# Decoder on one core: split peaks in rows 48 to 50 of the query stack, scores over 48 and 51 rows

## The chip, the cores and the metric

The kernel runs on one core of a Trainium2 chip. The metric is the device time in microseconds (us) of one execution, the median over several runs. A profile of one execution gives the rows below: PE is TensorE (PEld its weight loads), DVE is VectorE, ACT is ScalarE, POOL is GpSimd, SP is SyncE. PEclk is the clock that TensorE was granted, as a share of 2.4 GHz; it has two levels, 1.0 and 0.5.

## The reference

`x` is [8, 256, 128] in fp32: 8 batches of 256 tokens. Six layers follow one another, each as `x = x + layer(layernorm(x))`. Two of the three that matter here, cut down:

```python
def xattn(query, key, value, mask, Wq, bq, ..., Wo, bo):       # layer 2 (mask), layer 5 (causal, no biases)
    q, k, v = proj(query), proj(key), proj(value)              # 16 heads of 8
    q = q * cos + rotate_half(q) * sin; k = k * cos + rotate_half(k) * sin
    scores = where(mask, einsum('bhqd,bhkd->bhqk', q, k) / sqrt(8), -1e9)
    return einsum('bhqk,bhkd->bhqd', softmax(scores), v) @ Wo.T + bo
def attn(inputs, qkv_kernel, qkv_bias):                        # layer 4: causal, 16 heads of 8, no rotation
    ...
```

Layer 1 is an attention within segments of 64 tokens (16 heads of 64), layer 3 a mixture of 8 experts, layer 6 a feed-forward with ternary weights and a short convolution.

## The kernel before, in words

`decoder` calls one function a stage: `prepare` (weights, tables, fills), `segment_attention`, `attention_group` for layer 2 (names `cross0_...`, shown as `cross`), `expert_layer`, `attention_group` again for layers 4 and 5 together (names `self_...`), and `ternary_layer`. Each engine's program is written out by hand; engines meet at semaphores only.

In `attention_group` a head has 8 numbers, which bf16 alone would round too much. So q and k are each split into three bf16 parts, and six products of parts are stacked along the contraction: rows 0 to 47 of `q_stack` and `k_stack` hold six blocks of 8 rows (`PAIRS`). Each batch is a step, and a step computes the scores twice.

- "max" (L1230 to L1241): scores with queries on the partitions, over rows 0 to 95, of which rows 48 to 95 of `q_stack` are zero. DVE takes each query's peak from them (L1120 in layers 4 and 5, L1124 in layer 2).
- "parts" and "rows": DVE splits the peaks into three bf16 parts (L1147), PE transposes them (L1246), ACT copies them (L1042) and its DMA puts them into rows 96 to 98 of `q_stack` (L1044).
- "exp" (L1247 to L1270): scores with keys on the partitions, over all 128 rows. Rows 96 to 98 meet a -1 in `k_stack`, so the product comes out with its peak already taken off, and ACT applies the exponential (L1049). "pv" (L1289) multiplies with the values, in four groups of 32 output columns.

A unit is one bank of 512 fp32 columns. In layers 4 and 5 a step has 12 max units and 12 exp units, and each begins with a matmul that writes the causal mask (L1234, L1264: identity times mask, 128 rows), followed by four score matmuls of 128 columns (L1240, L1267). In layer 2 a step has 16 max units of two matmuls of 256 columns without a mask matmul (DVE adds the mask), and 16 exp units of a mask matmul (L1257) and two of 256 columns (L1259). 8 steps make layer 2, and 16 make layers 4 and 5.

The order is a table of slots (`schedule`): a step has 16 slots, and work of neighbouring steps is interleaved in them, the same on every engine. So a max unit of one step stands between exp units, transposes and projections of other steps. Max units have two banks (`p1`), exp units three (`p2`).

Rows that are never written later get their value once: DVE fills rows 32 to 127 of `q_stack` with zeros in `prepare` (L284, L285), POOL fills rows 32 to 127 of `k_stack` with -1 at the end of `segment_attention` (L524), which lends that memory for its own values until then.

Of the kernel before, what the change touches and what calls it, by code (L numbers as in the profile page):

```python
# [10 lines left out]
F32, F32R, BF16, I32, U8 = (mybir.dt.float32, mybir.dt.float32r, mybir.dt.bfloat16, mybir.dt.int32, mybir.dt.uint8)  # L11
# [17 lines left out]
TWO_MINUS_ONES = float(np.array([0xBF80BF80], np.uint32).view(np.float32)[0])  # L29
# [54 lines left out]
def prepare(nc, ctx, chip, a):  # L84
# [52 lines left out]
    with ExitStack() as tmp:  # L137
# [62 lines left out]
        with nc.Block() as block:  # L200
# [74 lines left out]
            def _(dve):  # L275
# [5 lines left out]
                    dve.wait_ge(dve_chain, chain[0])  # L281

                dve.memset(q_stack[32:64].bitcast(F32), 0.0)  # L284
                dve.memset(q_stack[64:128].bitcast(F32), 0.0)  # L285
                dve.memset(values[:, :, :, :, 8:9], 1.0)
                dve.memset(values[:, :, :, :, 9:32], 0.0)
                dve.wait_ge(loaded, everything)
# [34 lines left out]
                for n, src in enumerate((raw_w1[:].rearrange("p c d -> p (c d)"), raw_w2[:])):  # L323
                    link(dve.tensor_scalar(tern[:, n, :], src, size_inv[:, n:n + 1], ROUND, ALU.mult, ALU.add))
                    link(dve.tensor_scalar(tern[:, n, :], tern[:, n, :], ROUND, 1.0, ALU.subtract, ALU.min))
                    ins = dve.tensor_scalar(tern[:, n, :], tern[:, n, :], -1.0, None, ALU.max)
# [36 lines left out]
def segment_attention(nc, chip):  # L363
# [60 lines left out]
    with ExitStack() as ctx:  # L424
# [58 lines left out]
        keys_filled = sem("keys_filled")  # L483
# [3 lines left out]
        with nc.Block() as block:  # L487
# [12 lines left out]
            @block.gpsimd  # L500
            def _(pool):
                pool.wait_ge(stats_ready, 1)
                pool.tensor_tensor(rstd[:], var_eps[:], chip["minus_half"][:, 0:TILES], ALU.pow).then_inc(rstd_ready, 1)

                def do(what, n, s):
                    if what == "chunk":

                        (which, c), m, r, b = chunk_list[n], PROJ["chunk", n], n % RING, s[1] % 2
                        pool.wait_ge(proj_free[m % 2], after(s, NPROJ, m // 2 + 2))
                        pool.tensor_tensor(swapped[:, r, :], swapped[:, r, :], chip["seg_sin"], ALU.mult).then_inc(sin_ready, 1)  # L510
                        pool.wait_ge(sin_ready, after(s, NCH, n + 1))
                        if n == 0 and not at_start(s):

                            pool.wait_ge(scores_free, after((s[0], s[1] - 1), NU, 2))
                        dst = q[:, b, c, :].rearrange("p (s t) -> p s t", t=SEG) if which == "q" else k[:, b, c, :, 0:SEG]
                        pool.tensor_tensor(dst, term[:, r, :].rearrange("p (s t) -> p s t", t=SEG),
                                           swapped[:, r, :].rearrange("p (s t) -> p s t", t=SEG), ALU.add).then_inc(term_used, 1)

                run(pool, do)

                pool.wait_ge(pv_full, (STEPS - 1) * NP)
                pool.wait_ge(term_used, STEPS * NCH)
                for i, (lo, hi) in enumerate(((32, 64), (64, 128))):
                    pool.memset(chip["k_stack"][lo:hi].bitcast(F32), TWO_MINUS_ONES).then_inc(keys_filled, 1)  # L524
                    pool.wait_ge(keys_filled, i + 1)

            @block.scalar
            def _(act):
# [184 lines left out]
def attention_group(nc, chip, layers):  # L713
# [109 lines left out]
    with ExitStack() as ctx:  # L823
# [83 lines left out]

        def heads_of(stack, p, h, lo, n):

            return stack[:, p, h, lo:lo + n]  # L910

        with nc.Block() as block:

# [80 lines left out]
            def _(act):  # L994

                def do(what, n, s, u):
# [25 lines left out]
                    elif what == "hi":  # L1022
                        if s >= 2:

                            of = (q_in, k_in)[n]
                            act.wait_ge(of[(s - 2) % TURN], after_turn(s - 2, STACK_DMAS, STACK_DMAS))
                        act.wait_ge(full_ready, after(s, 2, n + 1))
                        act.activation(part[:, r, 0, n, :], full[:, n, :], ACT.Copy).then_inc(hi_ready, 1)
                    elif what == "mid":
                        act.wait_ge(rest_ready, after(s, 2, n + 1))  # L1030
                        act.activation(part[:, r, 1, n, :], rest[:, n, :], ACT.Copy).then_inc(mid_ready, 1)
                    elif what == "v_rows":
                        act.wait_ge(misc_full, u + 1)
                        src = misc_of(u)[:, 0:SEQ].rearrange("p (k e g d) -> p k g e d", k=2, e=4, g=4)
                        for k in range(2):
                            act.activation(values[:, b, k, :, 0:8].rearrange("p (g e) d -> p g e d", g=4), src[:, k], ACT.Copy)\
                               .then_inc(values_ready, 1)
                        act.wait_ge(values_ready, after(s, 2, 2))
                        act.sem_inc(misc_free[u % 2], 1)
                    elif what == "rows":  # L1040
                        act.wait_ge(misc_full, u + 1)
                        act.activation(peak_rows[:, b, :], misc_of(u)[:, 0:128].bitcast(BF16)[0:48, :], ACT.Copy).then_inc(misc_free[u % 2], 1)  # L1042
                        act.wait_ge(*freed(u))
                        act.dma_start(q_stack[96:99, b, :, :], peak_rows[:, b, :]).then_inc(peak_in[b], 16)  # L1044
                    elif what == "exp":
                        unit = after(s, NEXP, n)
                        act.wait_ge(probs_free, after(s, NEXP, n + 1))
                        act.wait_ge(exp_full, after(s, NEXP, n + 1))
                        act.activation(probs[:, unit % RING, :], p2[unit % BANKS][:], ACT.Exp,  # L1049
                                       scale=w["scale"]).then_inc(exp_done, 1)  # L1050
                    elif what == "drain":
                        act.wait_ge(probs_free, after(s, NEXP, (n + 1) * HALF + RING))
                        act.activation(o_cols[:, n, :], pv[:], ACT.Copy).then_inc(pv_free, 1)
                    elif what == "oT":
                        act.wait_ge(misc_full, u + 1)
                        if own_kv:
                            if s >= TURN:
                                act.wait_ge(y_in[b], after_turn(s, Y_DMAS, 0))
                            act.activation(oT[:, b, :].rearrange("p (j q r) -> p q j r", j=16, q=2),
                                           misc_of(u)[:, 0:SEQ].rearrange("p (q j r) -> p q j r", q=2, j=16), ACT.Copy).then_inc(misc_free[u % 2], 1)  # L1060
                        else:
                            act.activation(oT[:, b, :], misc_of(u)[:, 0:SEQ], ACT.Copy).then_inc(misc_free[u % 2], 1)
# [113 lines left out]
            def _(pe):  # L1176
                mm = nc.tensor.matmul

                def do(what, n, s, u):
# [41 lines left out]
                    elif what == "max":  # L1221
# [11 lines left out]
                        if causal:  # L1233
                            mm(heads[:, :, keys - 128:keys], ident_b[:], w["tri_q"][:, 0:nh, :], start=True, stop=False)  # L1234
                        for i in range(nh):
                            lhs = heads_of(q_stack, b, h0 + i, 128 * qh, 128)[0:96]

                            wide = 128 if causal else keys
                            for k0 in range(0, keys, wide):
                                ins = mm(heads[:, i, k0:k0 + wide], lhs, heads_of(k_stack, b, h0 + i, k0, wide)[0:96],  # L1240
                                         start=(not causal and i == 0), stop=(i == nh - 1 and k0 + wide == keys))  # L1241
                        ins.then_inc(max_full, 1)
                    elif what == "rows":
# [742 lines left out]
```

## Time and profile before

| | |
|---|---|
| median of 3 runs | 1332.78 us (1329.97 to 1334.55) |
| the profiled execution's own time | 1331.63 us |
| its span, first to last instruction | 1329.8 us |
| mean granted clock of TensorE | 0.909 |
| PE, DVE, ACT, POOL busy | 1076.0, 858.8, 673.3, 484.4 us |

Busy times overlap. A PE record lasts longer than the engine needs until the next one may start, so how close matmuls follow each other is read from their starts.

### The profile page before, as it was taken

The page shows a single profiled execution, that of the slowest core. Times are in us where ns is not written, and L with a number is a line of the kernel's source. Part 1 is how long each engine was busy: PE and PEld are TensorE (multiplying, and loading weights), DVE is VectorE, ACT ScalarE, POOL GpSimd, SP SyncE. Part 2 cuts the span into 40 slices and gives each one's busy share as a digit, 9 for nine tenths or more (in the row PEclk, how much of TensorE's full clock was granted, in tenths as well). Part 3 has the DMA queues.
Part 4 walks back from the last instruction along what each step waited for, and adds up shares of the span by engine and source line. Part 5 has one row for each costly group of instructions (what it writes and reads, how often), then busy time and mean ns, then how long its engine had stood idle before and what let it go on. Part 6 is the DMA issues. An engine that isn't in the chain of part 4 may idle for free. (4 is left out here: it accounts for less than half of the span.)

```text
span 1329.8 us, 26469 instructions
## 1 busy us (share of the span) xinstructions
PE 1076.0 (81%) x9145; PEld 723.4 (54%) x9145; DVE 858.8 (65%) x2545; ACT 673.3 (51%) x1608; POOL 484.4 (36%) x632
## 2 busy tenths in 40 slices
PE   2379999999549999844999999379898899992783
PEld 2247677677425665523666666246565566661342
DVE  7646666665258787366666666388887666636565
ACT  1136666667215555535788787135554555551221
POOL 0256777778045242032211112444444443401000
PEclk9969999999769999966999999579999999995967
DMA  3500000000143231031000000433453323400001
GB/s 104 81 1 2 2 0 0 0 0 2 35 46 47 30 50 27 2 92 35 1 0 0 0 0 1 73 48 49 48 61 39 53 41 40 50 3 1 0 0 32
DMA packets 65147, 36.43 MB, mean 27 GB/s; under 512 B 31073, under 2 KB 59672, under 8 KB 64920
## 3 DMA queue, kind: packets, MB, share of 16 engines
q1 hardware_dynamic: 56912, 25.03, 10.9%
q0 software_dynamic: 6912, 9.52, 6.6%
q8 instruction: 58, 0.95, 0.3%
q10 hardware_dynamic: 1224, 0.59, 0.2%
q14 instruction: 41, 0.34, 0.1%
HBM read 12.43 MB, written 1.05 MB: 10 GB/s over the span
## 5 line engine op out<-in xcount | busy, mean ns | idle before, releaser
L1049 ACT ACTIVATE self_probs<-self_scores_exp 128x512 f32<-128x512 f32 x192 | 113.7, 596 | 99.1 <-PE self_scores_exp L1267 92.1
L1120 DVE TENSOR_REDUCE self_peak<-self_scores_max 128x2 f32<-128x512 f32 (+1 forms) x192 | 130.7, 686 | 35.3 <-PE self_scores_max L1240 33.9
L1620 DVE TENSOR_TENSOR moe_h_low<-moe_h,moe_h_high 128x512 fp32r<-128x512 f32 x128 | 88.1, 688 | 75.3 <-ACT moe_h_high L1608 74.8
L510 POOL TENSOR_TENSOR seg_swapped<-seg_swapped,table 128x256 f32<-128x256 f32 x128 | 99.3, 776 | 69.8 <-DVE seg_swapped L616 69.7
L558 ACT ACTIVATE seg_probs<-seg_scores,seg_neg_peak 128x80 f32<-128x80 f32 x256 | 80.4, 327 | 85.1 <-DVE seg_neg_peak L619 85.1
L1124 DVE CUSTOM_DVE_ANT_0 cross_unused<-cross_scores_max,mask_q 128x256 bf16<-128x256 f32 x256 | 93.5, 419 | 21.2 <-PE cross_scores_max L1240 21.0
L1605 ACT ACTIVATE moe_h<-moe_h,b 128x512 f32<-128x512 f32 x128 | 84.7, 662 | 37.5 <-PE moe_h L1652 32.4
L1049 ACT ACTIVATE cross_probs<-cross_scores_exp 128x512 f32<-128x512 f32 x128 | 73.9, 596 | 58.0 <-PE cross_scores_exp L1259 57.2
L664 PE MATMUL seg_proj<-seg_xs,seg_w_qkv 128*128 128x256 f32 x256 | 92.6, 451 | 6.8 <-ACT seg_xs L542 5.7
L1597 POOL TENSOR_TENSOR moe_acc<-moe_scaled,moe_acc 128x512 f32<-128x512 f32 x28 | 36.0, 1287 | 144.3 <-DVE moe_scaled L1630 144.3
L1608 ACT ACTIVATE moe_h_high<-moe_h 128x512 fp32r<-128x512 f32 x128 | 76.7, 599 | 4.2
L1240 PE MATMUL self_scores_max<-k_stack,q_stack 96*128 96x128 bf16 x768 | 78.0, 226 | 0.0
L1267 PE MATMUL self_scores_exp<-q_stack,k_stack 128*128 128x128 bf16 x768 | 74.4, 219 | 0.0
L1289 PE MATMUL self_pv<-self_probs,values 128*32 128x256 f32 (+1 forms) x1024 | 68.3, 339 | 1.0 <-ACT self_probs L1049 1.0
L1240 PEld LDWEIGHTS self_scores_max<-k_stack,q_stack 96*128 96x128 bf16 x768 | 61.9, 101 | 11.4 <-issue 1.9
L1267 PEld LDWEIGHTS self_scores_exp<-q_stack,k_stack 128*128 128x128 bf16 x768 | 59.3, 98 | 10.3 <-issue 0.3
L615 DVE TENSOR_TENSOR seg_term<-seg_proj,table 128x256 f32<-128x256 f32 x128 | 53.0, 414 | 17.4 <-PE seg_proj L664 13.8
L1240 PE MATMUL cross_scores_max<-k_stack,q_stack 96*128 96x256 bf16 x256 | 48.9, 287 | 15.1 <-DVE cross_peak L1124 9.4
L1652 PE MATMUL moe_h<-moe_xT_high,moe_w_high 128*128 (+1 forms) x128 | 54.1, 423 | 6.2 <-PEq L1401 1.6
L616 DVE STREAM_SHUFFLE seg_swapped<-seg_proj 128x256 f32<-128x256 f32 x128 | 56.4, 440 | 0.0
L664 PEld LDWEIGHTS seg_proj<-seg_xs,seg_w_qkv 128*128 128x128 f32 x256 | 42.5, 207 | 23.4 <-DVE seg_swapped L616 10.9
L619 DVE TENSOR_REDUCE seg_neg_peak<-seg_scores 128x4 f32<-128x320 f32 x64 | 30.9, 483 | 37.5 <-PE seg_scores L677 37.5
(399 smaller groups left out, 2797.8 us busy)
## 6 DMA issues: line engine op xcount, KB each, us to landing
moe_raw<-in_L_ffn_W SPq DMA_DIRECT2D x16, 256.0 KB, 3.1
q_stack<-cross_part SPq DMA_DIRECT2D x48, 64.0 KB
k_stack<-cross_part POOLq DMA_DIRECT2D x48, 64.0 KB, 4.9
self_stages<-self_part SPq DMA_DIRECT2D x48, 64.0 KB
self_stages<-self_part POOLq DMA_DIRECT2D x48, 64.0 KB, 5.0
q_stack<-self_part SPq DMA_DIRECT2D x48, 64.0 KB
k_stack<-self_part POOLq DMA_DIRECT2D x48, 64.0 KB, 4.9
self_yT<-self_oT SPq DMA_DIRECT2D x128, 8.0 KB
```

Source lines behind the costliest of these rows:

```text
L510: pool.tensor_tensor(swapped[:, r, :], swapped[:, r, :], chip["seg_sin"], ALU.mult).then_inc(sin_ready, 1)
L558: ins = act.activation(probs[:, r, i, :], scores[n % 2][:, A_KEYS * i:A_KEYS * i + A_KEYS], ACT.Exp, bias=neg_peak[:, r, i:i + 1], accum_o ...
L664: ins = mm(proj[m % 2][:, 0:SEQ], w_qkv[:, at:at + 128], xs[:, b, :], start=True, stop=True)
L1049: act.activation(probs[:, unit % RING, :], p2[unit % BANKS][:], ACT.Exp, scale=w["scale"]).then_inc(exp_done, 1)
L1120: dve.reduce_max(peak[:, b, qh, h:h + nh], p1[n % 2][:].rearrange("p (h k) -> p h k", h=nh), AX.X)\
L1124: ins = dve.tensor_tensor_reduce(unused[:, (2 * n + i) % 4, :], p1[n % 2][:, SEQ * i:SEQ * i + SEQ], w["mask_q"][:, qh, 0:SEQ], 1.0, -3.0e ...
L1240: ins = mm(heads[:, i, k0:k0 + wide], lhs, heads_of(k_stack, b, h0 + i, k0, wide)[0:96], start=(not causal and i == 0), stop=(i == nh - 1 ...
L1267: ins = mm(out[:, i, q0:q0 + 128], heads_of(k_stack, b, h0 + i, 128 * kh, 128), heads_of(q_stack, b, h0 + i, 128 * kh + q0, 128), start=Fa ...
L1289: ins = mm(pv[32 * i:32 * i + 32, c + q0:c + 256], values[:, b, k2, 4 * g + i, :], src, start=(k2 == 0), stop=(k2 == 1))
L1605: act.activation(h_ps[s % RING][:], h_ps[s % RING][:], ACT.Gelu, bias=chip["b1"][:, s:s + 1]).then_inc(gelu_ready, 1)
L1608: act.activation(h_part[0][:, s % RING, :], h_ps[s % RING][:], ACT.Copy).then_inc(h_high, 1)
L1620: dve.tensor_tensor(h_part[1][:, s % RING, :], h_ps[s % RING][:], h_part[0][:, s % RING, :], ALU.subtract).then_inc(h_low, 1)
```

## The change

The peaks go to rows 48 to 50 of `q_stack`, directly behind the six blocks. The max scores contract rows 0 to 47 in place of 0 to 95, the exp scores rows 0 to 50 in place of 0 to 127. The fill of `q_stack` goes, and that of `k_stack` shrinks from two instructions to one.

```diff
@@ prepare, DVE
-                dve.memset(q_stack[32:64].bitcast(F32), 0.0)
-                dve.memset(q_stack[64:128].bitcast(F32), 0.0)
                 dve.memset(values[:, :, :, :, 8:9], 1.0)
@@ segment_attention, POOL
                 pool.wait_ge(term_used, STEPS * NCH)
-                for i, (lo, hi) in enumerate(((32, 64), (64, 128))):
-                    pool.memset(chip["k_stack"][lo:hi].bitcast(F32), TWO_MINUS_ONES).then_inc(keys_filled, 1)
-                    pool.wait_ge(keys_filled, i + 1)
+                pool.memset(chip["k_stack"][32:64].bitcast(F32), TWO_MINUS_ONES).then_inc(keys_filled, 1)
+                pool.wait_ge(keys_filled, 1)
@@ attention_group
         def heads_of(stack, p, h, lo, n):
-            return stack[:, p, h, lo:lo + n]
+            return stack[0:51, p, h, lo:lo + n]
@@ attention_group, ACT, "rows"
-                        act.dma_start(q_stack[96:99, b, :, :], peak_rows[:, b, :]).then_inc(peak_in[b], 16)
+                        act.dma_start(q_stack[48:51, b, :, :], peak_rows[:, b, :]).then_inc(peak_in[b], 16)
@@ attention_group, PE, "max"
-                            lhs = heads_of(q_stack, b, h0 + i, 128 * qh, 128)[0:96]
+                            lhs = heads_of(q_stack, b, h0 + i, 128 * qh, 128)[0:48]
...
-                                ins = mm(heads[:, i, k0:k0 + wide], lhs, heads_of(k_stack, b, h0 + i, k0, wide)[0:96],
+                                ins = mm(heads[:, i, k0:k0 + wide], lhs, heads_of(k_stack, b, h0 + i, k0, wide)[0:48],
```

Mask matmuls and projections stay 128x128, "pv" 128x32, the transposes of the peaks 128x64, the bias rows (L1315) and the transposes of `v_half` (L1219) 32x128. Counted along PE's order, neighbours with unlike tiles are:

| | before | after | new: into 64x128 | new: from 64x128 to 128x128 |
|---|---|---|---|---|
| layer 2 | 111 | 365 | 138 | 116 |
| layers 4 and 5 | 330 | 1010 | 384 | 296 |

Of the 412 new ones from 64x128 to 128x128, 202 lead to an fp32 matmul (a projection, values, output or transpose), the others to a bf16 mask.

## Rows read from the trace of the kernel before

**Rows 1.** The page: busy us by engine, granted clock in 40 slices.

```profile
PE 1076.0 (81%) x9145; PEld 723.4 (54%) x9145; DVE 858.8 (65%) x2545; ACT 673.3 (51%) x1608; POOL 484.4 (36%) x632
...
PEclk9969999999769999966999999579999999995967
```

**Rows 2.** Stretches: window, its us, each engine's busy us, clock, DMA.

```profile
101.70:340.60 238.90, 231.35 (x2745) 166.83 (x2741) 155.01 (x520) 159.67 (x635) 174.63 (x220) 1.00 0.00 1
402.00:560.00 158.00, 149.26 (x1279) 91.01 (x1282) 111.93 (x592) 91.28 (x183) 48.75 (x76) 1.00 0.26 33
905.00:1195.00 290.00, 268.63 (x3132) 182.47 (x3134) 206.01 (x526) 156.15 (x327) 110.38 (x160) 1.00 0.36 43
```

**Rows 3.** PE's waits from 905 to 1195 us: total, times, longest.

```profile
PE self_misc L1246 <- DVE self_peak_part L1147: 7.4, 7, 2.4
...
PE self_misc L1193 <- DVE self_xn L1098: 3.2, 3, 1.6
PE self_misc L1211 <- ACT self_xT L1005: 2.3, 4, 0.6
```

**Rows 4.** PE's waits from 405 to 560 us.

```profile
PE cross_scores_max L1240 <- DVE cross_peak L1124: 4.4, 14, 0.4
```

**Rows 5.** PE in order of time, 1009.35 to 1010.9: start, us, engine, line.

```profile
1009.52 0.39 PE L1267 MATMUL self_scores_exp<-q_stack,k_stack 128*128 128x128 bf16 x4
1009.74 0.27 PE L1234 MATMUL self_scores_max<-head_tri_q_mask,ident_b 128*128 128x256 bf16 x1
1009.85 0.39 PE L1240 MATMUL self_scores_max<-k_stack,q_stack 96*128 96x128 bf16 x4
1010.17 0.42 PE L1289 MATMUL self_pv<-self_probs,values 128*32 128x128 f32 x8
1010.53 0.28 PE L1264 MATMUL self_scores_exp<-head_tri_k_mask,ident_b 128*128 128x256 bf16 x1
1010.65 0.39 PE L1267 MATMUL self_scores_exp<-q_stack,k_stack 128*128 128x128 bf16 x4
```

**Rows 6.** PE in order of time, 1079.4 to 1081.6.

```profile
1079.65 0.44 PE L1314 MATMUL self_misc<-cross_w_out,self_oT 128*128 128x128 f32 x2
1080.02 0.48 PE L1315 MATMUL self_misc<-cross_out_bias,ones 1*128 1x128 f32 x2
1080.44 0.49 PE L1314 MATMUL self_misc<-cross_w_out,self_oT 128*128 128x128 f32 x2
```

**Rows 7.** PE in order of time, 202.0 to 204.2.

```profile
202.07 0.31 PE L672 MATMUL seg_scores<-seg_mask_b,ident_b 128*128 128x320 bf16 x1
202.31 0.77 PE L677 MATMUL seg_scores<-seg_k,seg_q 64*64 64x80 f32 x16
203.01 0.70 PE L664 MATMUL seg_proj<-seg_xs,seg_w_qkv 128*128 128x256 f32 x2
203.55 0.60 PE L685 MATMUL seg_pT<-table,seg_probs 128*80 128x128 f32 x4
203.98 0.38 PE L664 MATMUL seg_proj<-seg_xs,seg_w_qkv 128*128 128x256 f32 x1
```

**Rows 8.** Groups by line and shape: busy us, mean ns of one, idle before.

```profile
L1240 PEld LDWEIGHTS self_scores_max<-k_stack,q_stack 96*128 96x128 bf16 x768 | 61.9, 101 | 11.4 <-issue 1.9
L1267 PEld LDWEIGHTS self_scores_exp<-q_stack,k_stack 128*128 128x128 bf16 x768 | 59.3, 98 | 10.3 <-issue 0.3
L677 PEld LDWEIGHTS seg_scores<-seg_k,seg_q 64*64 64x64 f32 x1024 | 41.4, 139 | 16.6 <-issue 12.4
```

**Rows 9.** All engines in order of time: the fills, and what follows them.

```profile
8.57 5.18 DVE L285 MEMSET q_stack<- 64x6144 f32 x1 [1.32 <-issue]
18.60 0.23 DVE L289 CAST ident_b<-table 128x128 bf16<-128x128 f32 x1 [2.30 <-DMA cross_out_bias<-in_L_xattn_wo_b]
319.32 10.49 POOL L524 MEMSET k_stack<- 32x6144 f32 x2
352.14 0.71 POOL L958 TENSOR_TENSOR cross_rstd<-cross_var_eps,minus_half 128x2 f32<-128x2 f32 x1 [22.33 <-DVE cross_var_eps L1092]
```

## The prediction

> **What bounds the kernel now.** I read the page first, then the stretches, then who waits. The page shows a PE that is busy for 81% of a span of 1329.8 us, and its clock row a full clock over long runs of slices with dips between stages [rows 1]. The chain that ended last reaches back only a few us, so the bound is read stage by stage. The stretches show it for the two places that the change touches [rows 2]. In layer 2, from 402 to 560 us, PE is busy 149.3 of 158 us and the next engine, DVE, 111.9. In layers 4 and 5, from 905 to 1195 us, PE is busy 268.6 of 290 us and DVE 206.0. So in both PE sets the pace, at the full clock (1.00, which is 2.4 GHz), and what is added to PE's time there is added to the kernel, except for what falls into PE's own waits. Those are short: 21.4 us of recorded idle time in the later stretch and 8.7 in the earlier.
>
> The waits say what ends this idle time. In layers 4 and 5 the largest is the transpose of the peaks, 7.4 us in seven waits for DVE [rows 3]; in layer 2 it is the max units, 4.4 us in 14 waits for DVE to empty a bank [rows 4].
>
> **What the change can save.** Nothing that I can find on PE. A score matmul of 128 columns starts 0.055 us after the one before it: four of L1267 take 0.22 us from 1009.52 to 1009.74, with 128 rows, and the mask of 256 columns takes 0.11 [rows 5]. So time goes with columns. The rows change nothing where they can be compared: a weight load of 96 rows takes 101 ns and one of 128 rows 98, and both lie under running matmuls, since the matmuls keep their 0.055 us [rows 5, 8].
>
> The fills save nothing either. DVE's two zero fills take 5.2 us each (one row stands for both), but DVE stands 2.3 us later waiting for input DMAs until 18.60 us [rows 9]; without the fills it waits that much longer. POOL's fill ends at 329.8 us, and POOL's next work comes at 352.14 after 22.3 us of waiting for DVE [rows 9]; a fill half as long only lengthens that wait. If that cover were gone, the prices would be 10.4 and 5.2 us. The DMA of the peaks keeps its size, its queue and its place; I cost it at nothing.
>
> **What it adds: changes of the array's tile.** The score matmuls now sit in a 64x128 tile between neighbours in 128x128. What a change of tile costs, the trace shows in three places.
>
> First, columns. The four L1240 start at 1009.85 and should be through at 1010.07; "pv", which has 32 output columns, starts at 1010.17 [rows 5]. That is 0.10 us of nothing, while the step from L1267 to the mask L1234, both 128x128, has none. After the way back, the mask L1264 holds its follower for 0.12 us, where 0.11 is its stream: 0.01 more, since its weights could not be loaded ahead. So a change costs about 0.11 us where bf16 matmuls follow.
>
> Second, rows alone. L1314 (128 rows) and L1315 (1 row, a 32x128 tile) alternate with equal columns. A matmul in fp32 shows as two passes, and a pass of 128 columns takes 0.108 us where nothing interrupts: four L685 in 0.43 us, from 203.55 to 203.98 [rows 7]. Two passes should take 0.215 us; the steps are 0.37 into the one row and 0.42 back out of it [rows 6], so 0.155 and 0.205 us more. So a change of rows alone is not free; with fp32 followers it costs more than 0.10 us, as their longer weight loads stand in the open too.
>
> Third, 64 rows. The mask L672 has 320 columns, which at 0.43 ns a column (0.11 us for 256) stream in 0.14 us; L677 in its 64x64 tile starts after 0.24 [rows 7]: again 0.10.
>
> On this a rule of the Trainium skill bears, in TensorEngine Tiling (Array Packing), Key Properties: changing the tiling mode, and not merely the tile, drains TensorE. It speaks against this change. It gives the direction of the three readings above and the trace agrees with it, at 0.10 us a time; a reading in which only the columns count would leave the sum at zero.
>
> No row shows a 64x128 tile itself. I bound its change from below by 0.085 us (a little under the 0.10 of columns, in case half the rows leave the array sooner) and from above by 0.13 for bf16 followers and 0.205 for fp32 ones, and take 0.11 and 0.15, since every pair of tiles that the trace has comes out at nearly the same price.
>
> The sum, by the table of neighbours: layer 2 gets 138 + 116 = 254 new changes, layers 4 and 5 get 384 + 296 = 680, together 934. Of them 202 lead to fp32 matmuls. 732 x 0.11 + 202 x 0.15 = 80.5 + 30.3 = 111 us more of PE's time. The bounds are 934 x 0.085 = 79 us and 732 x 0.13 + 202 x 0.205 = 137 us.
>
> **How much of it falls into waits.** Recorded idle time in the two stretches is 30.1 us [rows 2]. The two views of waits list 29 and 21 waits behind it, and each is really some 0.16 us longer, since a record of 0.219 us (its mean) stands where the next could start after 0.055: 8 us for the 50, in all 38. Waits for work that doesn't start from PE just before shrink when PE comes later: the peaks, whose chain is held up by DVE copies that wait for DMAs, and the max units of layer 2. Short round trips stay: L1193 and L1211 behind their normalization and copy (3.2 and 2.3 us) [rows 3]; with their like I count some 12 us. So I take 25 us as swallowed, with ends at 0 and 38. What is left is 111 - 25 = 86 us.
>
> In order of time, what is late next: every exp unit, hence ACT's exponentials, which already wait for PE; DVE and ACT only get more idle time. Against the profiled execution's own 1331.6 us (its span and 1.8 us around it; 1.2 us below the median of the runs shown) the forecast is 1331.6 + 86 = 1418 us, 6% slower.
>
> **Rivals.**
> - *The change of tile is free for 64x128* (not slower). If only the columns counted, or 64x128 stood in the array as 128x128 does, then PE would take the same time: 1333 us, within 4 us. For it speaks that no row shows this tile, against it L1314 and L1315, where columns are equal and 0.155 to 0.205 us is lost each time. It decides below about 0.03 us a change, where 934 changes make no more than the waits can swallow (28 of 38 us).
> - *Weights are no longer loaded ahead.* If the loads of a 64-row tile waited for the matmul before, each of the 1,536 score matmuls of 128 columns in layers 4 and 5 would take its load's 0.098 us [rows 8] in place of 0.055; those of layer 2, with 256 columns, would not show it in full. That is 1536 x 0.043 = 66 us on top: 1484. Against it: L677 does 16 passes of 64 rows in 0.70 us with loads of 139 ns each, so they overlap [rows 7, 8]. The Trainium skill has such a rule, in TensorE: Matmul & The Clock Gate, The mechanism: loads overlap running matmuls only where the row group differs. Here all four matmuls of a unit use the same one; the trace doesn't bear it out, as L677 and L1267 overlap in the same rows.
> - *The clock falls.* The clock row has its dips where one stage ends and the next begins and PE waits [rows 1]; with 934 more stops of PE the two stretches could lose the full clock in places. If a quarter of their 448 us ran at 1.2 GHz, where streaming takes twice as long, that is up to 112 us more: 1530. Against it: the segment stage, with changes of tile and 64-row scores in it, holds 1.00 for 239 us [rows 2].
>
> **How the numbers follow.** Forecast 0.79, free change 0.08, weights 0.06, clock 0.05, and 0.02 for a gain that I don't see. The forecast's own range goes from 79 - 38 = 41 us to 137 us more: 1373 to 1468. It leaves out the rivals, about 2 in 10, so it is the range given. 0.3% (4 us) is what a measurement of this kernel can tell from no change. Faster by more than that gets 0.03, the same 0.06, slower 0.91.
>
> **What would show it.** Right: behind each mask matmul of layers 4 and 5 the first score matmul starts 0.10 us late, and again the matmul behind the last score; within a unit they stay 0.055 us apart; the segment stage and the experts keep their length; the stretch of 290 us grows by some 60 us and that of 158 us by some 22 us, at a clock of 1.00. Wrong: no such gap (free change), pitches of 0.1 us within a unit (weights), or a clock row with new dips inside the two stretches.

## The result, and the profile after

| us | before | changed |
|---|---|---|
| median of the runs shown | 1331.61 (1327.64 to 1334.55) | 1520.65 (1507.11 to 1648.14, 5 runs) |
| ratio | | 1.1361 [1.1324, 1.1398] |
| mean granted clock | 0.909 in the profiled execution | 0.731 to 0.824 |

The change makes the kernel 14% slower, by 189 us in the medians. The direction was forecast, the size was not: 1520.65 lies 53 us above the end of the range. Executions of the changed kernel differ from one another by 9%; a ratio leaves aside those that are over 1.5% longer than the fastest of their kernel, here the two longest. They order themselves by the clock: 1507.11 us at 0.824, 1520.65 at 0.818, 1560.73 at 0.787, 1648.14 at 0.731.

The page of the profiled execution of the changed kernel (1560.73 us with the little around its span):

```profile
span 1558.9 us, 26379 instructions
PE 1312.8 (84%) x9058; PEld 771.5 (49%) x9145; DVE 857.5 (55%) x2543; ACT 681.5 (44%) x1608; POOL 476.1 (31%) x631
PEclk9899999995699997699999555555555599955767
```

PE is busy for 237 us more than before [rows 1], every other engine for what it was. The clock row says where: ten slices in a row at 5, the first of them at the way in and the others in layers 4 and 5, where before had nine slices of 9 [rows 1]. A second profiled execution, of 1501.84 us, has several shorter stretches at 5 in the same place:

```profile
PE 1257.0 (84%) x9058; PEld 750.7 (50%) x9145; DVE 857.4 (57%) x2543; ACT 680.6 (45%) x1608; POOL 476.3 (32%) x631
PEclk9789999996599999589999955555759957997776
```

Stretches, in the columns of [rows 2], first of the longer execution, then of the shorter one (segment stage, layer 2, experts, and three pieces of layers 4 and 5):

```profile
908.00:1245.00 337.00, 319.48 (x1887) 161.65 (x1922) 152.25 (x352) 106.50 (x218) 81.17 (x116) 0.50 0.22 28
1245.00:1361.00 116.00, 112.12 (x1030) 63.25 (x1049) 66.73 (x174) 49.43 (x103) 41.07 (x64) 1.00 0.29 36
```
```profile
101.70:340.00 238.30, 230.16 (x2719) 166.76 (x2718) 150.98 (x510) 158.57 (x627) 166.99 (x216) 0.99 0.00 1
416.00:590.00 174.00, 168.12 (x1234) 81.57 (x1253) 106.03 (x549) 91.93 (x178) 41.13 (x64) 0.98 0.19 25
652.00:860.00 208.00, 200.07 (x801) 140.67 (x799) 131.53 (x194) 160.25 (x253) 40.24 (x32) 1.00 0.00 0
1118.00:1206.00 88.00, 84.75 (x805) 47.34 (x812) 56.15 (x146) 40.07 (x83) 33.74 (x52) 1.00 0.31 43
1211.00:1253.00 42.00, 40.34 (x222) 20.26 (x227) 14.49 (x38) 11.56 (x24) 8.35 (x13) 0.50 0.11 20
1279.00:1347.00 68.00, 65.84 (x621) 37.04 (x631) 36.74 (x93) 28.54 (x58) 15.99 (x25) 1.00 0.22 26
```

The segment stage, layer 2 and the experts hold the full clock in these stretches. Layer 2 reaches it later than before, though: its first step took 26.9 us at 0.59, where before it took 20.3 at 0.82. Layers 4 and 5 go to and fro between 0.50 (1.2 GHz) and 1.00 (2.4 GHz), with nothing in between that lasts: 337 us at 0.50 in the one execution, and in the other 88 us at 1.00 followed by 42 at 0.50. PE is busy for 95 to 97% of the time at either level, so it is not waiting that goes with the lower one.

What one step costs can be read from PE's starts: the time from one transpose of the peaks to the next, us.

| | before, 1.00 | changed, 1.00 | changed, 0.50 |
|---|---|---|---|
| layer 2 | 21.8 | 24.8 | |
| layer 4 | 19.4 to 22.3 | 23.0 | 36.2 to 39.8 |
| layer 5 | 19.7 to 22.0 | 23.3 to 24.3 | 38.7 to 41.2 |

So two things were added: some 2 to 4 us to every step at the full clock, and some 15 more to every step that falls to the lower one.

The first is the change of tile, seen in layer 5 of the shorter execution, PE in order of time (columns as in [rows 5]):

```profile
1289.89 0.28 PE L1231 MATMUL self_scores_max<-tri_q_mask,ident_b 128*128 128x256 bf16 x1
1290.10 0.39 PE L1237 MATMUL self_scores_max<-k_stack,q_stack 48*128 48x128 bf16 x4
1290.43 0.42 PE L1286 MATMUL self_pv<-self_probs,values 128*32 128x128 f32 x8
1290.78 0.28 PE L1261 MATMUL self_scores_exp<-tri_k_mask,ident_b 128*128 128x256 bf16 x1
1291.00 0.40 PE L1264 MATMUL self_scores_exp<-q_stack,k_stack 51*128 51x128 bf16 x4
1291.33 0.28 PE L1231 MATMUL self_scores_max<-tri_q_mask,ident_b 128*128 128x256 bf16 x1
1291.54 0.40 PE L1237 MATMUL self_scores_max<-k_stack,q_stack 48*128 48x128 bf16 x4
```

A mask of 256 columns now holds its follower for 0.21 to 0.22 us, where 0.11 is its stream; four L1264 hold the next mask for 0.33 where they held it for 0.22 [rows 5]. So 0.10 to 0.11 us is lost on the way into the 64x128 tile and 0.11 on the way out. Taken start by start, the first two matmuls of a unit are 0.065 to 0.067 us apart and the later ones 0.055 to 0.057: the weights are still loaded ahead. The step to "pv" (0.33 for the four L1237) is as it was, since its tile changed before too.

The second, in the same execution at the lower level:

```profile
1226.86 0.42 PE L1231 MATMUL self_scores_max<-tri_q_mask,ident_b 128*128 128x256 bf16 x1
1227.21 0.60 PE L1237 MATMUL self_scores_max<-k_stack,q_stack 48*128 48x128 bf16 x4
1227.75 1.08 PE L1286 MATMUL self_pv<-self_probs,values 128*32 128x256 f32 x8
```

The mask holds its follower for 0.35 us and the four scores for 0.54, where it was 0.21 and 0.33 at the full clock.

The fills in the same execution, all engines in order of time as in [rows 9]:

```profile
19.44 0.23 DVE L287 CAST ident_b<-table 128x128 bf16<-128x128 f32 x1 [16.13 <-DMA cross_out_bias<-in_L_xattn_wo_b]
...
315.02 5.21 POOL L521 MEMSET k_stack<- 32x6144 f32 x1
347.91 0.71 POOL L955 TENSOR_TENSOR cross_rstd<-cross_var_eps,minus_half 128x2 f32<-128x2 f32 x1 [27.68 <-DVE cross_var_eps L1089]
```

DVE's wait for the input DMAs grows from 2.3 to 16.1 us and POOL's wait for DVE from 22.3 to 27.7. The saved fills became waiting.

### The profile page after: what moved, and what is told of

Read it like the earlier page. It is cut to its first block and busy times, and to the rows that moved or that the text cites. A ratio compares the mean times of both kernels' runs of the same rounds, so it can differ in the third digit from the quotient of the medians.

```text
span 1558.9 us, 26379 instructions
## 1 busy us (share of the span) xinstructions
PE 1312.8 (84%) x9058; PEld 771.5 (49%) x9145; DVE 857.5 (55%) x2543; ACT 681.5 (44%) x1608; POOL 476.1 (31%) x631
## 5 line engine op out<-in xcount | busy, mean ns | idle before, releaser
L1264 PE MATMUL self_scores_exp<-q_stack,k_stack 51*128 51x128 bf16 x768 | 103.8, 278 | 16.0 <-issue 12.2
L1237 PE MATMUL self_scores_max<-k_stack,q_stack 48*128 48x128 bf16 x768 | 103.1, 277 | 10.9 <-DVE k_stack L1132 6.1
L1286 PE MATMUL self_pv<-self_probs,values 128*32 128x256 f32 (+1 forms) x1024 | 98.0, 471 | 0.0
L661 PE MATMUL seg_proj<-seg_xs,seg_w_qkv 128*128 128x256 f32 x256 | 89.0, 434 | 7.2 <-ACT seg_xs L539 5.7
L1237 PEld LDWEIGHTS self_scores_max<-k_stack,q_stack 48*128 48x128 bf16 x768 | 58.1, 117 | 54.7 <-issue 51.0
L1264 PEld LDWEIGHTS self_scores_exp<-q_stack,k_stack 51*128 51x128 bf16 x768 | 58.4, 117 | 52.4 <-issue 47.9
L1151 DVE RECIPROCAL self_inv_sum<-self_misc 128x8 f32<-128x8 f32 x64 | 8.9, 181 | 92.1 <-PE self_misc L1294 92.1
L1237 PE MATMUL cross_scores_max<-k_stack,q_stack 48*128 48x256 bf16 x256 | 51.8, 302 | 7.8 <-issue 5.2
L1256 PE MATMUL cross_scores_exp<-q_stack,k_stack 51*128 51x256 bf16 x256 | 51.5, 282 | 5.3 <-issue 4.3
```

The costliest lines, as they stand in the source:

```text
L661: ins = mm(proj[m % 2][:, 0:SEQ], w_qkv[:, at:at + 128], xs[:, b, :], start=True, stop=True)
L1264: ins = mm(out[:, i, q0:q0 + 128], heads_of(k_stack, b, h0 + i, 128 * kh, 128), heads_of(q_stack, b, h0 + i, 128 * kh + q0, 128), start=Fa ...
L1286: ins = mm(pv[32 * i:32 * i + 32, c + q0:c + 256], values[:, b, k2, 4 * g + i, :], src, start=(k2 == 0), stop=(k2 == 1))
```

## The experiments

The question is why layers 4 and 5 lose the full clock. Theory "stops": the 680 new changes of tile there interrupt PE, and the clock falls with the interruptions. Theory "rows": matmuls that contract fewer rows let it fall, whatever tile they sit in. The change does both at once. Each group of runs below stood beside its own runs of the kernel before, on three chips, where that kernel took 1330.2, 1332.0 and 1332.9 us in the median.

**The change once more.** The changed kernel without an edit.

> The changed kernel once more, to see a second execution's clock. Both theories: 1500 to 1650 us, 0.095 to 0.11 us lost at each change into or out of a 64x128 tile, and a granted clock at its lower level for a part of layers 4 and 5. If the loss of clock is a chance of the single execution, the stretch at the lower level has another length than the 334 us of the first profile.

1540.06 us in the median of four executions (1501.84 to 1605.39, at clocks of 0.827 down to 0.760). The spread belongs to the kernel: the same program on the same chip has a different share of its layers 4 and 5 at 0.50 each time.

**Fewer rows in the old tile.** 65 and 68 rows instead of 96 and 128. The tile stays 128x128, so PE has the changes of tile of before. The peaks move to rows 65 to 67; the rows that are dropped hold zeros in `q_stack`, so the scores are the same.

```diff
-            return stack[:, p, h, lo:lo + n]
+            return stack[0:68, p, h, lo:lo + n]
...
-                        act.dma_start(q_stack[96:99, b, :, :], peak_rows[:, b, :]).then_inc(peak_in[b], 16)
+                        act.dma_start(q_stack[65:68, b, :, :], peak_rows[:, b, :]).then_inc(peak_in[b], 16)
...
-                            lhs = heads_of(q_stack, b, h0 + i, 128 * qh, 128)[0:96]
+                            lhs = heads_of(q_stack, b, h0 + i, 128 * qh, 128)[0:65]
...
-                                ins = mm(heads[:, i, k0:k0 + wide], lhs, heads_of(k_stack, b, h0 + i, k0, wide)[0:96],
+                                ins = mm(heads[:, i, k0:k0 + wide], lhs, heads_of(k_stack, b, h0 + i, k0, wide)[0:65],
```

> The kernel before, with the peaks in rows 65 to 67: the max scores contract 65 rows and the exp scores 68, so nearly as few rows as in the change, but in the 128x128 tile; tile changes as before (111 and 330). Theory of the tile changes (they alone cost time, and their stops take the clock): 1332 us, within 5 us, clock 0.91. Rival, fewer rows (the array's lighter work takes the clock): 1370 to 1500 us with new stretches at the lower level in layers 4 and 5.

1346.2 us (1331.14 to 1350.48), a ratio of 1.0088 [1.0057, 1.012]. The stretch of [rows 2] in layers 4 and 5:

```profile
905.00:1200.00 295.00, 268.77 (x2937) 184.71 (x2989) 206.84 (x519) 147.70 (x311) 107.99 (x159) 0.94 0.34 41
```

Its clock is 0.94 where it was 1.00, with not one change of tile more. Most steps keep their 19 to 22 us; the first took 24.1 us at 0.50 (before 18.8 at 0.95), and three later ones, the last of them in layer 5, took 22.6 to 29.8 at 0.66 to 0.87. Layer 2 keeps 21.8 us a step. One such execution would show little: the run with the bias in 128 rows, further down, contracts as many rows as before and has single steps at 0.87 and 0.92 in the same place. What tells is the ten executions: a mean clock of 0.893 against 0.906, and only the shortest, 1331.14 us, at 0.906. So rows alone can lower the clock, but at 65 and 68 they cost 14 us and not 100, which is less than the rival of this run expected (1370 us or more).

**Stops alone.** The kernel before, with a matmul of one row and two columns, in a 32x128 tile, behind each mask matmul. Its operand `ident_b[0:1, 1:3]` is zero, so it adds nothing to the scores. Changes of tile: 256 more in layer 2, 768 more in layers 4 and 5, against 254 and 680 of the change.

```diff
                             mm(heads[:, :, keys - 128:keys], ident_b[:], w["tri_q"][:, 0:nh, :], start=True, stop=False)
+                            mm(heads[:, 0, keys - 128:keys - 126], ident_b[0:1, :], ident_b[0:1, 1:3], start=False, stop=False)
...
                             mm(bank[:], ident_b[:], w["mask_k"][:], start=True, stop=False)
+                            mm(bank[:, 0:2], ident_b[0:1, :], ident_b[0:1, 1:3], start=False, stop=False)
...
                             mm(out[:, :, 0:128], ident_b[:], w["tri_k"][:, 0:nh, :], start=True, stop=False)
+                            mm(out[:, 0, 0:2], ident_b[0:1, :], ident_b[0:1, 1:3], start=False, stop=False)
```

> The kernel before with all its rows, and behind each mask matmul one matmul of 1 row and 2 columns that adds zeros, in a 32x128 tile: 256 more tile changes in layer 2 and 768 in layers 4 and 5 (the change has 254 and 680 more). Theory of the tile changes: slower by about as much as the change, 1420 to 1650 us, and the clock falls to its lower level in layers 4 and 5 as it did there. Rival, fewer rows take the clock: the changes cost 1024 x 0.11 = 113 us less what waits swallow, 1420 to 1435 us, and the clock stays at 1.00 in both layers.

1409.67 us (1404.84 to 1414.61), 1.0591 [1.055, 1.0632], at clocks of 0.902 to 0.909, those of before. Its clock row, layers 4 and 5, and two changes in order of time:

```profile
PEclk9979999999589999859999995589999999997876
```
```profile
905.00:1255.00 350.00, 333.49 (x3422) 205.92 (x3479) 221.69 (x547) 159.04 (x330) 118.18 (x171) 0.98 0.29 37
```
```profile
1190.02 0.38 PE L1234 MATMUL self_scores_max<-tri_q_mask,ident_b 128*128 128x512 bf16 x1
1190.33 0.17 PE L1235 MATMUL self_scores_max<-ident_b 1*128 1x2 bf16 x1
1190.43 0.40 PE L1241 MATMUL self_scores_max<-k_stack,q_stack 96*128 96x128 bf16 x4
1190.66 0.65 PE L1211 MATMUL self_misc<-self_xT,cross_w_q_rot 128*128 128x256 f32 x2
```

The one-row matmul starts 0.31 us after a mask that streams for 0.22, and the scores follow 0.10 us behind it. Per change that is 77.7 / 1024 = 0.076 us net of what the waits take, in all a little less than the 1420 to 1435 us expected. The layers keep the clock, all but the first step of layer 4, which took 28.3 us at 0.51 (before 18.8 at 0.95): there the clock came back later. So more stops than the change has, about as long, give the cost of the stops and, behind that step, no loss of clock. Theory "stops" falls as the sole cause.

**Fewer stops, fewer rows.** The changed kernel, with each causal mask of layers 4 and 5 written as two matmuls of 64 rows (`ident_low` and `low_q`, `low_k` hold the lower halves). The masks of the exp scores are split in the same way. Mask and scores then share the 64x128 tile: 522 changes of tile in layers 4 and 5 instead of 1010. The masks' columns stream twice.

```diff
-                            mm(heads[:, :, keys - 128:keys], ident_b[:], w["tri_q"][:, 0:nh, :], start=True, stop=False)
+                            mm(heads[:, :, keys - 128:keys], ident_b[0:64, :], w["tri_q"][0:64, 0:nh, :], start=True, stop=False)
+                            mm(heads[:, :, keys - 128:keys], chip["ident_low"][:], w["low_q"][:].broadcast_to([64, nh, 128]), start=False, stop=False)
...
```

> The change, and in layers 4 and 5 the causal masks too are made in the 64x128 tile, by two matmuls of 64 rows each (64 mask rows at a time, from partitions 0 to 63): mask and scores then share a tile, and layers 4 and 5 have 522 tile changes (before 330, the change 1010), at the price of 16 x 8192 more mask columns, 55 us of PE time at the full clock. Theory of the tile changes: the clock holds in layers 4 and 5, and the time is 1332 + 21 (layer 2) + 55 + 192 x 0.11 - some 15 = 1400 to 1425 us. Rival, fewer rows take the clock: even fewer rows are busy than in the change, so the clock falls for at least as long, and with the added columns the time is 1550 us or more.

1699.88 us (1696.32 to 1710.98), 1.2793 [1.2741, 1.2846], at a clock of 0.72 to 0.73. The clock row, the experts, and layers 4 and 5:

```profile
PEclk9799999955999968999965555555555555555677
```
```profile
650.00:860.00 210.00, 202.81 (x810) 142.82 (x808) 132.37 (x196) 162.72 (x257) 40.27 (x32) 1.00 0.00 0
905.00:1495.00 590.00, 587.10 (x3339) 335.69 (x3340) 227.07 (x540) 161.85 (x328) 122.44 (x181) 0.50 0.16 23
```

Half of the stops gone, and all 590 us run at 0.50, with PE busy for 587.1 of them; the steps take 39.6 to 45.2 us, and four executions agree within 1%. With fewer stops the clock should have held if stops took it (1400 to 1425 us); it fell for longer than ever. What the masks have lost is rows, and what they have gained is a second stream of their columns; no run separates these two. The Trainium skill says in TensorE: Matmul & The Clock Gate, Part 1, that the clock is set by how busy TensorE has been of late. If busy means matmuls in flight, this row does not agree with it, nor does the changed kernel, which is as busy at 0.50 as at 1.00.

**Rows and stops together, in two ways.** First the kernel with the one-row matmuls, scores at 65 and 68 rows (both edits above in one). Then the changed kernel with its scores at 64 rows each: the same 64x128 tile and the same changes of tile as the change, 16 and 13 rows more. The rows 48 to 63 of the max scores are the three of the peaks and zeros; max rows 48 to 50 hold the peaks of a use before, which the softmax cancels, and `q_stack[32:64]` gets its zero fill back.

```diff
+                dve.memset(q_stack[32:64].bitcast(F32), 0.0)
...
-            return stack[0:51, p, h, lo:lo + n]
+            return stack[0:64, p, h, lo:lo + n]
...
-                            lhs = heads_of(q_stack, b, h0 + i, 128 * qh, 128)[0:48]
+                            lhs = heads_of(q_stack, b, h0 + i, 128 * qh, 128)
...
-                                ins = mm(heads[:, i, k0:k0 + wide], lhs, heads_of(k_stack, b, h0 + i, k0, wide)[0:48],
+                                ins = mm(heads[:, i, k0:k0 + wide], lhs, heads_of(k_stack, b, h0 + i, k0, wide),
```

> The kernel before with both: scores over 65 and 68 rows in the 128x128 tile, and the 1-row matmul behind each mask with its 1024 more tile changes. No 64x128 tile is in it. Theory A (the clock goes by the rows that are busy, and stops dilute them further): longer stretches at the lower level than either part alone brought (none in layers 4 and 5 for the stops, some 40 us for the rows), 1440 to 1600 us. Rival B (a 64x128 tile counts for half an array, whatever its rows): no more loss of clock than the rows alone had, 1410 to 1430 us.

> The change with all 64 rows of its 64x128 tile contracted, in both score products: same tiles, same tile changes, 64 rows busy in place of 48 and 51. (Max scores then meet peaks of three steps earlier in rows 48 to 50, which the softmax cancels.) Theory A (the rows that are busy count): clock and time go towards those of the run with 65 and 68 rows and the same stops, 1440 to 1490 us. Rival B (the 64x128 tile counts as such): as the change, 1500 to 1650 us.

Stops with 65 and 68 rows: 1452.68 us (1440.4 to 1456.48), 1.0897 [1.0827, 1.0967], clock 0.868 to 0.884. Scores at 64 rows: 1464.54 us (1423.97 to 1494.17, four executions) at 0.835 to 0.891. Layers 4 and 5 of the one and of the other:

```profile
905.00:1275.00 370.00, 364.98 (x3268) 212.71 (x3266) 209.85 (x522) 152.06 (x316) 117.04 (x171) 0.84 0.27 35
```
```profile
905.00:1310.00 405.00, 399.64 (x3331) 210.72 (x3335) 231.03 (x565) 171.50 (x354) 124.96 (x180) 0.85 0.27 34
```

Against the kernel before, stops alone cost 77.7 us and rows alone 14.2; both together cost 122.5, which is 30.6 more than the sum. So stops do matter for the clock once the rows are few. (The parts ran on another chip than the two together; by the ratios it is 29 us.) The tile itself makes no difference that shows: 64 rows in the 64x128 tile and 65 and 68 rows in the 128x128 tile, each with its stops, come out alike, at 0.85 and 0.84 in these stretches. And 64 rows against 48 and 51, in equal tiles at equal stops: 1424 to 1494 us against 1502 to 1648 for the change's nine executions. No execution of the one reaches the other. The two ran on different chips; on each the kernel before took the same time within 0.2%.

**Each half of the change.** The max scores at 48 rows and all else as before; and the exp scores at 51 rows with the max scores at 65. In the second, rows 48 to 50 of the max scores hold the peaks of a use before, which shift all of a row alike.

```diff
-                            lhs = heads_of(q_stack, b, h0 + i, 128 * qh, 128)[0:96]
+                            lhs = heads_of(q_stack, b, h0 + i, 128 * qh, 128)[0:48]
...
-                                ins = mm(heads[:, i, k0:k0 + wide], lhs, heads_of(k_stack, b, h0 + i, k0, wide)[0:96],
+                                ins = mm(heads[:, i, k0:k0 + wide], lhs, heads_of(k_stack, b, h0 + i, k0, wide)[0:48],
```
```diff
-        def heads_of(stack, p, h, lo, n):
+        def heads_of(stack, p, h, lo, n, rows=51):
...
-            return stack[:, p, h, lo:lo + n]
+            return stack[0:rows, p, h, lo:lo + n]
...
-                        act.dma_start(q_stack[96:99, b, :, :], peak_rows[:, b, :]).then_inc(peak_in[b], 16)
+                        act.dma_start(q_stack[48:51, b, :, :], peak_rows[:, b, :]).then_inc(peak_in[b], 16)
...
-                            lhs = heads_of(q_stack, b, h0 + i, 128 * qh, 128)[0:96]
+                            lhs = heads_of(q_stack, b, h0 + i, 128 * qh, 128, 65)
...
-                                ins = mm(heads[:, i, k0:k0 + wide], lhs, heads_of(k_stack, b, h0 + i, k0, wide)[0:96],
+                                ins = mm(heads[:, i, k0:k0 + wide], lhs, heads_of(k_stack, b, h0 + i, k0, wide, 65),
```

> The change's first half alone: the max scores contract 48 rows in a 64x128 tile, the peaks stay in rows 96 to 98 and the exp scores contract 128 rows. 185 more tile changes in layer 2, 320 in layers 4 and 5. The tile changes at the 0.076 us each that the 1024 of the last run came to: 505 x 0.076 = 38 us, 1370 us at the clock of before. Theory A and B both: half of the score matmuls have lost their rows, so the clock falls in parts of layers 4 and 5 only: 1370 to 1450 us. Rival (either half is enough): 1470 us or more.

> The change's other half alone: peaks in rows 48 to 50, the exp scores contract 51 rows in a 64x128 tile; the max scores contract 65 rows in the 128x128 tile. Their rows 48 to 50 hold peaks of three steps earlier, so the peaks are taken relative to those, which the softmax cancels. 241 and 360 more tile changes: 601 x 0.076 = 46 us, 1378 us at the clock of before. Theory A: max scores have few rows as well, so the clock falls nearly as far as in the change, 1430 to 1600 us. Theory B: as with the max half alone, 1378 to 1450 us.

Max alone: 1391.15 us (1378.83 to 1395.69), 1.0422 [1.0356, 1.0488]. Exp alone: 1391.83 us (1377.69 to 1418.71), 1.0387 [1.0323, 1.045]. Layers 4 and 5 of the two:

```profile
905.00:1245.00 340.00, 324.25 (x3161) 189.83 (x3159) 226.08 (x551) 159.59 (x333) 120.18 (x179) 0.92 0.32 40
```
```profile
905.00:1245.00 340.00, 329.06 (x3162) 195.06 (x3163) 223.76 (x549) 161.72 (x334) 120.96 (x177) 0.91 0.31 40
```

Each half costs some 61 us in the medians, together 122, and the whole 189; by the ratios the halves cost 56 and 52. The max half brings 505 new changes of tile, the exp half 601; at the 0.076 us of the stops alone these are 38 and 46 us, so some 23 and 16 are left for the clock in the medians, 18 and 6 by the ratios. It stands at 0.92 and 0.91 in this stretch. The whole, with 934 changes, has 118 left (189 - 71; 110 by the ratio). The clock's share is no sum over the halves. For the exp half, theory A had expected 1430 us or more, since its max scores too have only 65 rows. That missed: 1391.83 lies in the range of theory B.

**More rows, and fewer stops of before.** Three tries for a faster kernel. The peaks in rows 125 to 127, so that the max scores contract 125 rows. The output bias added by 128 rows (a `row0` with ones in its first row, times the bias in all rows) in place of one, which takes away 59 changes of tile. And both.

```diff
-                        act.dma_start(q_stack[96:99, b, :, :], peak_rows[:, b, :]).then_inc(peak_in[b], 16)
+                        act.dma_start(q_stack[125:128, b, :, :], peak_rows[:, b, :]).then_inc(peak_in[b], 16)
...
-                            lhs = heads_of(q_stack, b, h0 + i, 128 * qh, 128)[0:96]
+                            lhs = heads_of(q_stack, b, h0 + i, 128 * qh, 128)[0:125]
...
-                                ins = mm(heads[:, i, k0:k0 + wide], lhs, heads_of(k_stack, b, h0 + i, k0, wide)[0:96],
+                                ins = mm(heads[:, i, k0:k0 + wide], lhs, heads_of(k_stack, b, h0 + i, k0, wide)[0:125],
```
```diff
-                            ins = mm(out, chip["ones"][0:1, :], w["out_bias"][:], start=False, stop=(qh == 1))
+                            ins = mm(out, chip["row0"][:], w["out_bias"][:], start=False, stop=(qh == 1))
```

> The other direction: the kernel before with the peaks in rows 125 to 127, so that the max scores contract 125 rows in place of 96 (the added ones are zeros); nothing else, no tile change more or less. Theory A: layers 4 and 5 hold the full clock at least as well, and the stretches at the lower level at the start of layers 2 and 4 end earlier or the same: 1322 to 1332 us. Rival (before, the clock is at its full level wherever PE sets the pace): 1331 us, within 3 us.

> A version of the kernel before with fewer tile changes: the output bias is added by a matmul of 128 rows (a tile with ones in row 0 and zeros below, times the bias broadcast to all partitions) in place of one of 1 row, so projection and bias share the 128x128 tile. 31 fewer tile changes in layer 2, 28 fewer in layers 4 and 5, all with fp32 neighbours. At 0.155 to 0.205 us each: 59 x 0.18 = 11 us less of PE's time, 1321 to 1326 us. Rival (these stops lie in waits): 1332 us, within 3 us.

> Both at once: 125 rows in the max scores, and the bias in 128 rows with 59 fewer tile changes. If the bias version alone lost part of its gain to the clock in layers 4 and 5, more busy rows give it back: 1318 to 1325 us. Rival: no better than the bias version alone, 1326 us.

| | us | ratio to before |
|---|---|---|
| 125 rows | 1334.54 (1330.33 to 1338.51) | 1.0001 [0.9981, 1.0022] |
| bias in 128 rows | 1326.37 (1319.94 to 1330.44) | 0.9972 [0.9945, 0.9999] |
| both | 1329.33 (1328.06 to 1335.54) | 0.998 [0.9961, 0.9999] |

At 96 and 128 rows these layers hold the full clock nearly throughout (1.00 from 905 to 1195 us [rows 2]), so more rows have little to give, and the 1318 to 1325 us hoped for from both did not come. The bias saves 3.8 us, 0.3%, at the edge of what can be told, and a third of the 11 us expected; 59 changes at 0.076 us would be 4.5. A step of layer 2 goes from 21.8 to 21.1 us. The run with the bias has the lowest median of the study.

## Why the prediction was wrong

**The step that failed** is the rival "The clock falls", which got 5 in 100, with the range drawn so as to leave it out; the forecast's sum has nothing for it. I set it aside because "the segment stage, with changes of tile and 64-row scores in it, holds 1.00 for 239 us" [rows 2]. That stage still holds 0.99, but it did not speak for layers 4 and 5, where the edited scores brought the clock down: 91 and 139 us of the two profiled executions, worked out below. The sign that the prediction itself had named for this, new dips of the clock row inside the stretches, is what came. The mechanism I gave that rival was off too: I let the clock fall by stops of PE, and the run with stops alone keeps it; here it fell where the matmuls also contracted fewer rows. That the rival's price, 112 us for "a quarter of their 448 us" at 1.2 GHz, leads to 1530 and so close to 1520.65 is in part luck: the quarter was a guess, and nine executions spread from 1502 to 1648 us.

**The sum of the changes of tile** held. At the full clock a step of layer 2 grew by 3.0 us, eight of them by 24 (forecast: "some 22"). For layers 4 and 5 the run with 64 rows has whole steps at the full clock, in the same tiles and with the same matmuls as the change: 23.3 us in layer 4 and 24.2 in layer 5, against 20.7 and 19.9 before in the same steps. Eight times 2.6 and eight times 4.3 are 55 us (forecast: "some 60"). Together 79 against the 86 forecast; how that splits into 111 us of cost and 25 that the waits swallow was not measured. The places are those named, 0.10 to 0.11 us behind each mask and as much in front of the next. On this the rule in the Trainium skill, TensorEngine Tiling (Array Packing), Key Properties, that a change of tiling mode drains TensorE, is borne out for a change of rows alone: the trace agrees, with 0.10 to 0.11 us.

**What was left out** closes the account. In the shorter profiled execution 15 steps of layers 4 and 5 take 443.6 us. Before they took 301.9, and with 51 us for the changes of tile (8 x 2.6 + 7 x 4.3) they would take 353. So the lower clock took 91. 79 + 91 = 170, and the execution is 1501.84 - 1331.6 = 170 us longer. In the longer one the 15 steps take 492.1, that is 139 for the clock; 79 + 139 = 218 of its 229 us. The other 11 lie behind the last of these steps, where 161 us follow in place of 150. The first step of layer 2 lost a few us to the clock too, which this account leaves out, so that it closes to some 4 us and not better.

**The other rivals.** That the change of tile is free is refuted by the 0.10 us and by the stops alone (+77.7 us). That weights would no longer be loaded ahead is refuted by the matmuls of a unit, which stay 0.055 to 0.067 us apart. Time went neither to the fills, which were hidden as said, nor to another engine: DVE, ACT and POOL have the busy time of before.

**What is shown and what is open.** Shown, with tiles and stops equal, is that fewer contracted rows lower the granted clock here: in the old tile (0.906 to 0.893 in the mean, +14 us), in the old tile with stops (+43 us over the stops alone), and in the new tile (1502 to 1648 us for 48 and 51 rows, 1424 to 1494 for 64). The masks in 64 rows fit this, but their columns also stream twice. That stops add to it when rows are few is shown by the 30.6 us above. How the loss in the change divides between rows and stops is not shown. Open is also why layer 2, with the same rows and 254 new changes, keeps 0.98 to 1.00 behind its first step, and why an execution drops for the one stretch and not for the other; no run here tells that apart.

## What to carry to other kernels

Shrinking a contraction removes no time from TensorE where time goes with columns, and it can cost twice: by a change of tile at each border to matmuls of 128 rows, and by the clock. Where a profile shows long runs of the full clock, look at what the edit does to the work inside each matmul as well as to the gaps between them, price the loss of the clock from rows at both levels, and do not let one calm stage elsewhere talk its chance down. If a stage must have short contractions, filling them up to 64 rows inside the same tile was the cheaper form here (1465 us against 1521 and 1540), and 65 and 68 rows, in the tile of their neighbours, were cheaper still (1346).

## What the runs showed of the hardware

- The granted clock fell in layers 4 and 5 while PE was busy for 95 to 99.5% of the stretch (337 us at 0.50 in the change, 590 us with the masks in 64 rows). The rows that made the difference were mostly rows of zeros in `q_stack`: those between 48 or 51 and 64 (all but the three of the peaks), and those that were dropped from 96 and 128 down to 65 and 68.
- A change of tile by rows alone (128x128 to 64x128 and back) takes 0.10 to 0.11 us at the full clock, like the one by columns [rows 5].
- The same program takes 1502 to 1648 us, by how long layers 4 and 5 stay at 0.50; with the masks in 64 rows, always at 0.50 there, it stays within 1%.
